# Two-layer attention block: the first layer's queries and keys projected features-first, with the group's steps placed by one table

## The edit

Queries and keys are projected with the features on the partitions: the weights (128 input rows by 128 features) are the stationary side and 512 tokens stream. The stationary side is the bare code minus 8 in the matmul's type, which holds it without a low part, so two matmuls (tokens high, tokens low) are issued for each of the 4 input blocks; each input block's product goes to a bank of its own. A unit (step "P", in two halves) is one head by 512 tokens. Its four banks are scaled per feature and summed: the first by ACT, three by DVE (step "A"). DVE makes the product with the sine across the halves (two instructions on 64 partitions each, step "D"), POOL the one with the cosine and their sum (step "R"), and ACT and DVE split the result (step "C"); the turning of queries and keys on PE is gone. Values are projected for two groups at once, 256 columns a tile, with three matmuls (step "V"). All steps of a group, with its weight pieces ("W") and the next group's first units, are placed by one table of positions along the 48 attention steps. DVE copies every fourth turned probability block out of PSUM, where it was every third; the pool of those tiles has 5 places, where it had 6; probability tiles are packed at their own lengths. Some buffers of the second layer lie elsewhere.

```diff
 RF = HEADS // KVH
 HALF = HD // 2
-QC, GC = RF * HD, (RF + 2) * HD
-RC = (RF + 1) * HD
+PIECE = KT * HD
 SCALE0 = float(HD) ** -0.5
 CH = 4
 NS = RF * NT
-NPT = 6
+NPT = 5
 STEPS = RF * (NT + CH)
...
+        v0 = sb("v0", [3, NT, HD])
+        prob = sb("prob0", [2 * HIGH_ROWS + LOW_ROWS])
+        pT = sb("pT", [NPT, CH * P])
+        raw = sb("raw", [3, TOK])
         identb = sb("identb", [P], BF16); maskb = sb("maskb", [P], BF16)
-        rot1 = sb("rot1", [RC]); mask_f = rot1[:, :P]; rot2 = sb("rot2", [RC])
-        pT = sb("pT", [NPT, CH * P])
         nmax = sb("nmax", [NS]); psums = sb("psums", [NS]); prec = sb("prec", [NS])
-        cos = sb("cos", [NT, HALF]); sin = sb("sin", [NT, HALF])
-        st_codes = sb("st_codes", [GC], I32); st_scales = sb("st_scales", [GC]); st_w = sb("st_w", [GC])
-        w_hi = sb("w_hi", [KT, GC], F32R); w_lo = sb("w_lo", [KT, GC], F32R)
+        sb("rest_of_small", [32])
+        wv0_hi = sb("wv0_hi", [KT, 2 * HD], F32R); wv0_lo = sb("wv0_lo", [KT, 2 * HD], F32R)
+        wc = sb("wc", [3, KT, HD], F32R)
+        cos = sb("cos", [TOK]); sin = sb("sin", [TOK])
+        part = sb("part", [2, HID]); crossed = sb("crossed", [HID]); direct = sb("direct", [HID]); mask_f = direct[:, :P]
+        qk_scales = sb("qk_scales", [KVH * (RF + 1) * KT])
+        st_codes = sb("st_codes", [PIECE], I32); st_scales = sb("st_scales", [PIECE]); st_w = sb("st_w", [PIECE])
...
+        ROWS_AT = [9.8, 7.8, 7.2, 12.9, 5.8, 6.2, 5.5, 4.2, 19.5, 19.8, 21.5, 22.9, 10.9, 7.1, 17.2, 10.2, 30.2, 36.8,
+            34.5, 37.2, 24.8, 23.7, 26.5, 24.5, 49.2, 46.5, 46.8, 48.6, 38.2, 36.2, 35.5, 37.5]
+        PARTS_AT = [7.8, 13.9, 15.9, 18.9, 26, 28.3, 29, 29.3, 33.6, 38.9, 40.3, 41.6, 42.3, 43.3, 44, 47, 49.6, 50.9,
+            51.9, 56]
+        SUMS_AT = [8.2, 13.7, 15.7, 17.7, 26.4, 28.4, 29.1, 30, 33.1, 38.3, 40.8, 41.4, 42.1, 44, 44.9, 47.5, 50.6,
+            50.7, 51.6, 56]
+        CROSSED_AT = [14.1, 22.1, 28.8, 31.2, 40.4, 43.2, 46.6, 49.8, 51.5, 56]
+        ROTATED_AT = [14.7, 21.5, 27.7, 34.5, 40.9, 42, 42.9, 46.9, 49.4, 56]
+        SPLIT_AT = [0.5, 2.5, 3.3, 6.9, 7, 7.7, 17.1, 23.8, 33.4, 37.7]
+        VALUES_AT = [-0.5, 19.4, 21.1, 22.1, 22.4, 24, 28.9, 34]
+        CODES_AT = [15.7, 23.7, 37.4, 42, 56]
+        OUT_CODES_AT = [10.1, 22, 34, 49.7]
+        VALUE_CODES_AT = [19.3, 29.3]
+        EARLY_AT = [43.8, 47.8, 50.8, 54.8]
...
+            for g in range(KVH):
+                more = g + 1 < KVH
+                placed = []
+                def place_step(at, *step):
+                    placed.append((at, len(placed), step))
+                if g:
+                    for o in range(NT):
+                        place_step(o, "O", g - 1, out_tiles[o])
+                waiting = []
+                for n in range(STEPS):
+                    h, j = divmod(n, NT + CH)
+                    c, j = (1, j) if j < NT else (0, j - NT)
+                    place_step(NT + n, "T", g, h, c, j)
+                    waiting.append(("PV", g, h, c, j))
+                    if len(waiting) == 3:
+                        place_step(NT + n, *waiting.pop(0))
+                for step in waiting:
+                    place_step(NT + STEPS, *step)
+                for n in range(NS):
+                    place_step(ROWS_AT[n], "S", g, *divmod(n, NT))
+                units = [(g, 2, 1), (g, 2, 0), (g, 3, 1), (g, 3, 0)]
+                if more:
+                    units += [(g + 1, s, b) for s in (RF, 0, 1) for b in (1, 0)]
+                for n, unit in enumerate(units):
+                    for half in range(2):
+                        place_step(PARTS_AT[2 * n + half], "P", *unit, half)
+                        place_step(SUMS_AT[2 * n + half], "A", *unit, half)
+                    place_step(CROSSED_AT[n], "D", *unit)
+                    place_step(ROTATED_AT[n], "R", *unit)
+                turned_units = [(RF, 1), (RF, 0), (0, 1), (1, 1), (0, 0), (1, 0), (2, 1), (2, 0), (3, 1), (3, 0)]
+                for n, (s, b) in enumerate(turned_units):
+                    place_step(SPLIT_AT[n], "C", g, s, b)
+                if g % 2 and more:
+                    for t in range(NT):
+                        place_step(VALUES_AT[t], "V", (g + 1) // 2, t)
+                codes = [("c", g, 3)]
+                if more:
+                    codes += [("c", g + 1, s) for s in (RF, 0, 1, 2)]
+                pieces = [(CODES_AT[n], piece) for n, piece in enumerate(codes)]
+                pieces += [(OUT_CODES_AT[h], ("o", g, h)) for h in range(RF)]
+                if g % 2 == 0 and g + 2 < KVH:
+                    pieces += [(VALUE_CODES_AT[n], ("v", g // 2 + 1, n)) for n in range(2)]
+                for at, piece in pieces:
+                    place_step(at, "W", piece)
+                if not more:
+                    for n, at in enumerate(EARLY_AT):
+                        place_step(at, "E", n)
...
+        def slot_free(engine, step):
+            n = item_index[step]
+            if n < 2:
+                engine.wait_ge(S["ar_evac"], NT)
+                return
+            last = items[n - 2]
+            if last[0] == "S":
+                engine.wait_ge(S["exp_done"], NS * last[1] + s_index[last[2:]] + 1)
+            elif last[0] == "V":
+                engine.wait_ge(S["v_hi_done"], NT * last[1] + last[2] + 1)
+            else:
+                engine.wait_ge(S["part_added"], 3 * unit_index[last[1:4]] + (3 if last[4] else 1))
+        def slot(step):
+            return big[item_index[step] % 2]
+        def channel_scales(g, s, k):
+            at = (g * (RF + 1) + columns.index(s)) * KT + k
+            return qk_scales[:, at:at + 1]
+        def rotated(s, b):
+            return raw[:, raw_place[s], b * HID:(b + 1) * HID] if s in raw_place else direct[:]
...
-            def dequantise(used, width):
-                dve.wait_ge(S["st_loaded"], 32 * (used + 1))
-                if used:
-                    dve.wait_ge(S["st_hi"], used)
-                    dve.wait_ge(S["st_lo"], used)
-                V.scalar_tensor_tensor(st_w[:, :width], st_codes[:, :width], -8.0, st_scales[:, :width],
-                                       ALU.add, ALU.mult).then_inc(S["st_deq"], 1)
+            def dequantise(n):
+                piece = staged[n]
+                dve.wait_ge(S["st_loaded"], loaded_value[n])
+                if piece[0] == "c":
+                    c = c_index[piece]
+                    if c >= 3:
+                        dve.wait_ge(S["proj_done"], 4 * (c - 2))
+                    V.tensor_scalar(wc[:, c % 3].rearrange("p k n -> p (k n)"), st_codes[:], -8.0, None, ALU.add
+                                    ).then_inc(S["st_deq"], 1)
+                    return
+                n_split = split_index[piece]
+                if n_split:
+                    dve.wait_ge(S["st_hi"], n_split)
+                    dve.wait_ge(S["st_lo"], n_split)
+                V.scalar_tensor_tensor(st_w[:], st_codes[:], -8.0, st_scales[:], ALU.add, ALU.mult).then_inc(S["st_deq"], 1)
...
-            def project_out_of_psum(g):
-                for t in range(NT):
-                    ps = big[t % 2]
-                    dve.wait_ge(S["proj_done"], NT * g + t + 1)
-                    if t or g:
-                        dve.wait_ge(S["rot_added"], NT * g + t)
-                    src = ps[:, :RC].rearrange("p (h two i) -> p h two i", two=2, i=HALF)
-                    cs = cos[:, t].unsqueeze(1).to_broadcast([P, 2 * (RF + 1), HALF])
-                    sn = sin[:, t].unsqueeze(1).to_broadcast([P, RF + 1, HALF])
-                    r2 = rot2[:].rearrange("p (h two i) -> p h two i", two=2, i=HALF)
-                    V.tensor_tensor(rot1[:].rearrange("p (h i) -> p h i", i=HALF),
-                                    ps[:, :RC].rearrange("p (h i) -> p h i", i=HALF), cs, ALU.mult)
-                    V.scalar_tensor_tensor(r2[:, :, 0], src[:, :, 1], -1.0, sn, ALU.mult, ALU.mult)
-                    V.tensor_tensor(r2[:, :, 1], src[:, :, 0], sn, ALU.mult).then_inc(S["rot_mul"], 1)
...
+                elif what == "A":
+                    g, s, b, half = a
+                    u, ps = unit_index[g, s, b], slot(("P", *a))
+                    dve.wait_ge(S["proj_done"], 2 * u + half + 1)
+                    if not half:
+                        dve.wait_ge(S["part_first"], u + 1)
+                    for k in range(2 * half, 2 * half + 2):
+                        if k == 0:
+                            continue
+                        if k > 1:
+                            dve.wait_ge(S["part_added"], 3 * u + k - 1)
+                        V.scalar_tensor_tensor(part[:, u % 2], ps[:, k % 2 * HID:(k % 2 + 1) * HID], channel_scales(g, s, k),
+                                               part[:, u % 2], ALU.mult, ALU.add).then_inc(S["part_added"], 1)
+                elif what == "D":
+                    u = unit_index[tuple(a)]
```

(259 more changed lines are left out.)

550 lines of the change are left out of this document (223 added, 327 removed).

## What the kernel has to compute

```python
def _dequant(codes, scales):                 # GS = 128
    w = codes.astype(jnp.float32) - 8.0
    return w * jnp.repeat(scales, GS, axis=0)

def _L0_attn_ref(xn, q_codes, q_scales, k_codes, k_scales, v_codes, v_scales, o_codes, o_scales):
    q = xn @ _dequant(q_codes, q_scales)     # 512 -> 32 heads of 128
    k = xn @ _dequant(k_codes, k_scales)     # 512 -> 8 heads of 128
    v = xn @ _dequant(v_codes, v_scales)     # 512 -> 8 heads of 128
    q, k = _rope(heads(q)), _rope(heads(k))  # pairs (even, odd) rotated by position
    k, v = repeat(k, 4), repeat(v, 4)        # 4 query heads for one key head
    scores = einsum("bhqd,bhkd->bhqk", q, k) * 128 ** -0.5 + causal_mask
    out = einsum("bhqk,bhkd->bhqd", softmax(scores), v)
    return out @ _dequant(o_codes, o_scales) # 4096 -> 512

# whole model
xn = layernorm(x); x = x + _L0_attn_ref(xn, ...) + _L0_ffn_ref(xn, ...)   # base matrix + routed LoRA
xn = layernorm(x); x = x + _L1_attn_ref(xn, ...) + _L1_ffn_ref(xn, ...)   # 32 heads of 16; 64 experts, top 16
```

## Baseline

| | before |
|---|---|
| median time of the runs | 1923.71 us |
| the profiled execution: its own time, its span | 1929.15 us, 1927.2 us |
| granted TensorE clock, mean | 0.987 |
| PE busy | 1769.6 us (92%) |
| DVE busy | 1049.8 us (54%) |
| ACT busy | 805.4 us (42%) |
| POOL busy | 574.5 us (30%) |
| chain that ended last, share of PE / DVE / ACT | 80% / 8% / 6% |

### Its profile

One profiled execution on the slowest core, in us unless ns is written; L12 is line 12 of the kernel. 1 busy time (PEld: TensorE's weight loads), 2 busy tenths in 40 slices (PEclk: granted clock), 3 DMA queues, 4 the chain that ended last, 5 costly groups with the idle time before them and its releaser, 6 DMA issues.

```text
span 1927.2 us, 26815 instructions
## 1 busy us (share of the span) xinstructions
PE 1769.6 (92%) x10344; PEld 1210.9 (63%) x10344; DVE 1049.8 (54%) x1691; ACT 805.4 (42%) x1665; POOL 574.5 (30%) x465
## 2 busy tenths in 40 slices
PE   5788899899899899899899899898899999999998
PEld 4676686686677677677677668667677434344443
DVE  6235445535535535544544544546555797968941
ACT  2015405504514513523532541543001486858874
POOL 2335424524533533532532542544100100000300
PEclk9989999999999999999999999999899999989999
DMA  4001201100200200110110111020400220304001
GB/s 146 33 1 39 72 1 39 55 17 28 66 17 12 72 28 12 55 44 11 57 44 1 55 39 53 12 96 16 75 1 1 51 35 17 63 2 68 23 2 44
DMA packets 35563, 72.30 MB, mean 38 GB/s; under 512 B 6768, under 2 KB 10096, under 8 KB 35440
## 3 DMA queue, kind: packets, MB, share of 16 engines
q1 hardware_dynamic: 35440, 70.60, 13.1%
HBM read 55.63 MB, written 2.10 MB: 30 GB/s over the span
## 4 chain that ended last, share of the span: by engine, by line
PE 80%; DVE 8%; ACT 6%; issue 3%; DMA 1%; POOL 1%; SPq 0%; ACTq 0%; DVEq 0%
PE big L231 11%; PE big L233 10%; PE big L232 10%; PE cb L1438 9%; PE cb L1630 7%; PE tb L1614 5%; PE tb L1425 5%; PE cb L231 4%; PE cb L233 4%; PE cb L232 4%; PE big L1529 3%; ACT prob L1069 3%; DVE nmax L775 2%; PE cb L1614 1%; DVE st_w L657 1%
## 5 line engine op out<-in xcount | busy, mean ns | idle before, releaser
L1234 POOL TENSOR_TENSOR prob<-prob,prec 128x640 f32<-128x640 f32 (+7 forms) x256 | 292.9, 1148 | 434.7 <-DVE prec L748 432.9
L930 DVE TENSOR_REDUCE mpart<-big 128x2 f32<-128x1024 f32 x256 | 310.6, 1225 | 69.5 <-PE big L1529 68.1
L1438 PE MATMUL cb<-pT,v 128*128 128x512 f32 (+3 forms) x768 | 308.7, 488 | 0.9
L1183 ACT ACTIVATE prob<-tb 128x512 f32<-128x512 f32 x409 | 228.4, 598 | 81.5 <-PE tb L1614 67.6
L1069 ACT ACTIVATE prob<-big,nmax 128x640 f32<-128x640 f32 (+7 forms) x256 | 188.8, 740 | 145.6 <-DVE nmax L775 144.7
L775 DVE TENSOR_REDUCE nmax<-big 128x1 f32<-128x640 f32 (+7 forms) x256 | 192.1, 753 | 63.3 <-PE big L1413 59.6
L231 PE MATMUL big<-kT_hi,qT_hi 128*128 128x512 f32 (+3 forms) x384 | 187.8, 489 | 34.7 <-ACT prob L1069 33.3
L1425 PE MATMUL tb<-ident,prob 128*128 128x128 f32 x1152 | 190.5, 276 | 31.4 <-DVE pT L789 31.4
L231 PE MATMUL big<-w_hi,xnT_hi 128*128 128x512 f32 (+1 forms) x512 | 174.4, 341 | 10.3 <-POOL wo_lo L1208 9.5
L1529 PE MATMUL big<-kst,qst 48*128 48x512 f32 x512 | 179.0, 458 | 3.9 <-DVE mpart L930 3.6
L1425 PEld LDWEIGHTS tb<-ident,prob 128*128 128x128 f32 x1152 | 131.9, 141 | 79.8 <-ACT pT L1078 43.7
(11 more groups left out here) (232 smaller groups left out, 3225.5 us busy)
## 6 DMA issues: line engine op xcount, KB each, us to landing
st_codes<-in_qkv_codes SPq DMA_DIRECT2D x32, 384.0 KB, 3.1
st_scales<-in_qkv_scales SPq DMA_DIRECT2D x32, 384.0 KB, 3.8
st_codes<-in_o_codes SPq DMA_DIRECT2D x32, 256.0 KB, 2.6
st_scales<-in_o_scales SPq DMA_DIRECT2D x32, 256.0 KB, 3.4
qst<-comp_hi SPq DMA_DIRECT2D x64, 64.0 KB, 2.4
kst<-comp_hi SPq DMA_DIRECT2D x64, 64.0 KB, 2.4
x<-in_x SPq DMA_DIRECT2D x4, 512.0 KB, 5.5
wqk_f<-in_wqk SPq DMA_DIRECT2D x4, 512.0 KB, 4.6
```

The source lines that it names most:

```text
L930: V.tensor_reduce(mpart[:, m % 2, 2 * p:2 * p + 2, i, kc:kc + 1], bank[:].rearrange("p (h n) -> p h n", h=2), AXX, ALU.max, negate=True).t ...
L1234: G.tensor_tensor(p, p, prec[:, k:k + 1].to_broadcast([P, n]), ALU.mult).then_inc(S["norm_done"], 1)
L1438: T.matmul(cb[u % 2][:, lo:], v0[:, j], pT[:, n % NPT, lo:], start=j == 0, stop=j == CH * (c + 1) - 1).then_inc(S["step_done"], 1)
```

## A guess before measuring

The prediction took PE to bound the first layer's eight groups. From 1924 us it took 115 (PE work), 45 (idle time filled) and 10 (overlap), and added 10 (slots): about 1765 us, range 1710 to 1835.

## Timing with the edit

The edit saved 6.1% of the run time.

The changed kernel takes 1811.36 us (median of 4 runs, 1805.49 to 1811.58); the kernel before took 1925.03 us beside it. The ratio is 0.9394, with a 95% interval of 0.9376 to 0.9413: 114 us, or 6%, faster.

What follows compares the result with a forecast made beforehand.

Steps and rivals of the forecast that it cites:

- PE work that is no longer there: First layer's projection and turning on PE: 76 us less projection and 35 to 48 us less turning, about 115 us.
- The size of the new projection: PE's matmuls for queries, keys and values: 150 + 46 = 196 us, against 272 us for the old projection.
- Turning: PE's 320 turnings of query and key blocks, at about 0.11 to 0.15 us each, go: 35 to 48 us off.
- The step that took a microsecond of PE work for a microsecond of time: First layer's eight groups: PE bounds them, so about 115 us less PE work takes about 115 us off the path.
- the filling of idle time: Projection halves spread among the attention's waits fill part of PE's about 100 us idle over the groups: 30 to 60 us.
- a first projection that overlaps the feed-forward part: The first group's projection runs during the feed-forward part, which saves perhaps 10 us.
- Its added work: DVE, per group: gains about 33 us of work (30 bank sums, 20 half-height products) and loses about 17.
- The slots: PSUM slots shared with scores: held for two DVE passes, 1.4 us against 0.94 us of matmuls; about 10 us taken back.
- strongest way to the other side: Each of 160 projection halves delays score rows 1.4 us: 224 us against 160 saved, near 1985 us; slower 0.06.

## Looking back

### Why the prediction was right in sum and wrong in its terms

The prediction was 1765 us, with a range of 1710 to 1835 us; 1811 us lies in the range, 46 us above its likeliest case. The gain was forecast as 160 us and was 114 us by the medians, 117 us by the spans of the two profiles.

**The main cause of the gain is PE work that is no longer there**, as forecast. From start to start the trace shows 273.7 us of projection before and 231.0 us after, and 57.2 us of turning queries and keys before and none after: 100 us of the 117 us between the spans, where 115 us were forecast. Two runs show what such work is worth. With a third matmul put back into the new projection (75 us of PE work) the kernel took 1869.8 us, 58 us more. With one of three matmuls taken from the old projection (91 us) the kernel before took 1867.1 us, 58 us less. The work taken off is only worth this where the new steps are well placed, as the run with the steps apart shows below.

**The size of the new projection was wrong.** The forecast counted all matmuls at the pace of an undisturbed stream, 0.235 us for 512 columns, and put the projection's gain at 76 us. The old projection kept to that pace (273.7 us for 272). The new one took 231.0 us for 196, so that 42.7 us were gained. Its queries and keys are issued four matmuls at a time between other steps, and the first of four took 0.396 us to the start of the next one, not 0.235 us: 26 us over the 160 halves. What held the second matmul there isn't shown. Turning was missed to the other side: 35 to 48 us were forecast, and 57.2 us were there, with the waits for copies and splits between the turned banks.

**The step that took a microsecond of PE work for a microsecond of time was too simple.** It held for 64% in the old kernel, where the projection stood alone: with one matmul of three gone, PE waited for POOL's rotation (16.4 us) and ACT's copies of the values (9.0 us). It held for 78% in the new one, where the third matmul filled 14.5 us in which PE had idled.

**The step that failed most is the filling of idle time.** The prediction gave 30 to 60 us to it, because the halves of the projection stand among the attention steps now, and 10 us more to a first projection that overlaps the feed-forward part. All that isn't projection or turning gave 17 us, which holds both of these and what goes against them. PE's idle time over the whole run fell by only 23.6 us (157.6 to 134.0 us), 15 us of it inside the groups. The time behind the last matmul of a score row grew from 15.6 to 50.8 us, with waits for the slot of another row, for normalised probabilities or for the split of queries. What the 10 us came to isn't shown apart; the part of the run ahead of the first turning of probabilities is 22.5 us shorter.

Much of what was missed is on DVE. Its added work was put at 16 us a group, 128 us in all, and measured 191 us (1049.8 to 1240.4 us). POOL's was put at 5 us a group, 40 us in all, and measured 97.5 us (574.5 to 672.0 us). DVE's product with the sine, two instructions on 64 partitions each, took 162 us, about 2.0 us a unit (one head by 512 tokens). With one instruction of 128 partitions in its place, which leaves out the crossing of the halves, the kernel took 1771.3 us: 40 us faster, near the forecast. With a useless maximum of 1.21 us behind that one instruction, which gives DVE most of its load back but releases POOL early, it took 1791.8 us. So a third to a half of the 40 us is the time that DVE's queue is held ahead of maxima, sums and copies: 20 of 40 us by the medians, 12 of 35 us between the executions with a granted clock of 0.982. The rest goes with POOL, which waits for the sine product ahead of its second pass (88.9 us with the pair, 53.6 us with the one, 38.1 us with the one and the maximum). How much of that rest is the wait and how much the shorter meeting with POOL's own reads wasn't parted.

**The slots were rightly given little.** The prediction feared that two DVE sums in series hold a PSUM slot that score rows need, and took back 10 us. In the changed kernel PE waited for these sums for 10.9 us in all. With one sum a unit in place of three, which leaves out two of four scales, the kernel took 1793.0 us: 18 us less, for slots and 92 us of DVE together.

**Without the placement there is no gain.** With the next group's units put behind the attention steps, the same work took 1933.0 us, 122 us more than with the table, and all of the gain was lost. The prediction's strongest way to the other side, some 1985 us by PE waiting for two DVE passes at each half, is seen here in part: PE idled for 73 us more, 57.1 us of it in waits for DVE's sums at the units' own matmuls. The other 48 us are PE's busy time, some 40 us of them by the clock (an estimate: PE was busy for 87 us more at the lower level, and its matmuls take nearly twice the time there). The granted clock fell to 0.80 and 0.76 in stretches where PE waited up to 1.99 us between halves, while it was 1.00 in the attention steps ahead of them; those are mixtures of the two levels, 1.2 and 2.4 GHz, and a matmul of 512 columns at the lower one starts 0.43 us after the last one and not 0.235 us. The Trainium skill, "TensorE: Matmul & The Clock Gate", section "HAM oscillation — how this bites in real kernels", describes a kernel whose engine falls back to the low level when bursts of matmuls are parted by waits, there by longer ones, for DMA; this trace agrees that the level falls between such bursts.

### What to carry to other kernels

Matmuls taken off or put on a PE that is 92% to 93% busy changed the time by 64% to 78% of their own here, so discount them by what the engines behind the same PSUM slots still need. A matmul that comes first in a short burst cost more than one in a stream (0.396 against 0.235 us). When work moves from PE to DVE, cost each new instruction by its operands: beside a busy POOL a product with two inputs in SBUF took 1.65 us, and a sum of the same width out of PSUM 0.75 us. Place such work among other work: the same steps in one block cost 122 us here.

### What the runs showed of the hardware

A DVE product with both inputs in SBUF (64 partitions by 512) is lengthened by POOL, and one that reads PSUM and SBUF is not. The changed kernel's timelines at 414 us, DVE and then POOL:

```profile
412.64 1.54 DVE L868 SCALAR_TENSOR_TENSOR part<-big,qk_scales,part 128x512 f32<-128x512 f32 x2 [0.36 <-PE big L1498]
414.21 0.69 DVE L876 TENSOR_TENSOR crossed<-part,sin 64x512 f32<-64x512 f32 x1
414.91 1.68 DVE L877 TENSOR_TENSOR crossed<-part,sin 64x512 f32<-64x512 f32 x1
```

```profile
414.32 1.73 POOL L1356 TENSOR_TENSOR direct<-part,cos 128x512 f32<-128x512 f32 x1 [0.93 <-DVE part L868]
416.74 1.28 POOL L1359 TENSOR_TENSOR direct<-direct,crossed 128x512 f32<-128x512 f32 x1 [0.69 <-DVE crossed L877]
```

The first product takes 0.69 us, and POOL's pass, started during it, takes 1.73 us, where the shortest of the run takes 1.27 us. The second product starts with POOL at work and takes 1.68 us; it ends 0.54 us after that pass of POOL. Over the run the second product takes 0.685 us on average where POOL is idle beside it (34 of 80) and 1.648 us where POOL works throughout (7). The bank sums, with one input in PSUM, take 0.749 and 0.748 us in the same two cases. With POOL's cosine product held back until the sine products were done, these took 0.786 and 0.790 us. The Trainium skill, "SBUF — State Buffer", section "Who interferes with whom", says that a DVE instruction with two SBUF inputs contends with a GpSimd instruction that reads SBUF; this trace agrees, with the numbers above.

The halved number of partitions bought nothing: with POOL idle the product took 0.685 us on 64 partitions and 0.682 us on 128 (20 of the 80, in the run with one product).
